# A recurrent layer, sparse attention and routed experts on one core: first stages joined, mask built inside attention

## The edit

load_and_norm and build_mask are gone as blocks. rnn_layer now issues the weights' loads and then x (nine loads; the last waits until the attention products have been read, since the attention weights use the last image's place in x_sb). The weights' scales are found on DVE before it takes the statistics of x, which then run while ScalarE scales and POOL subtracts for the hi and lo parts. Group statistics are finished in two parts, of 28 and 4 images. Attention weights are loaded, centred and multiplied ahead of all else on TensorE. The two triangles of the mask are placed by DMA during the steps. The moved rows (sm) have two buffers, and the last two blocks' guards are placed earlier. The layer norm factors are saved inside rnn_layer, and attention builds the rest of the mask on DVE while the factors are loaded and POOL scales x.

```diff
-def load_and_norm(nc, d, x_sb, scale_cb, shift_cb):
-
-    NLOAD = 8
...
+def rnn_layer(nc, d, x_sb, scale_cb, shift_cb, ln_r, spikes, mask, wa, bqk, wvx, bvx):
...
+    CHUNKS = ((0, 4), (4, 8), (8, 12), (12, 16), (16, 20), (20, 24), (24, 28), (28, 30), (30, 32))
+    EARLY = 28
...
+        other = h_parts[:, 1].rearrange("q a k t b -> q (a k t b)").bitcast(F32)
+        stats = other[:, 0:384].rearrange("p (b h s) -> p b h s", h=2, s=6)
+        mv = other[:, 384:448].rearrange("p (b s) -> p b s", s=2)
+        moments, gn = (other[:, i:i + 64].rearrange("p (a b) -> p a b", a=2) for i in (448, 512))
+        group_mean = other[:, 576:704]
+        t1, t2, gr, vm, e2, halves = (other[:, i:i + B] for i in range(704, 896, B))
+        bn = other[:, 896:904]
+        nb_out = other[:, 904:905]
+        spare = x_sb[:, B - 1, :]
+        w_t = spare[:, 0:3 * C].rearrange("p (k c) -> p k c", k=3)
+        wo, bv_cols, bq_cols = (spare[:, i * C:(i + 1) * C] for i in (3, 4, 5))
+        bq, bk, bv = (spare[:, i:i + 1] for i in range(6 * C, 6 * C + 3))
+        w_mean = spare[:, 6 * C + 4:6 * C + 7]
+        w_copy = spare[:, 7 * C:8 * C]
...
-        sm = st.sb("sm", [B, 3, T])
+        sm = [st.sb(f"sm{p}", [B, 3, T]) for p in range(2)]
...
+        ps_w = [ps_h[0][i][:].rearrange("q g m t b -> q (g m t b)") for i in range(2)]
...
+        NLOADS = 14
+        CONSTS = 6
+        SPLITS = 6
...
             def _(sp):
-                for dst, name in ((w_hh, "L0_conv_w_hh"), (w_ih, "L0_conv_w_ih"), (w_out, "L0_conv_w_out"),
-                                  (mean_w[:], "c_mean")):
+                for dst, name in ((w_in[:], "L0_conv_w_in"), (w_hh, "L0_conv_w_hh"), (w_ih, "L0_conv_w_ih"),
+                                  (w_out, "L0_conv_w_out")):
                     sp.dma_start(dst, d[name]).then_inc(loaded, 16)
+                for i, (b0, b1) in enumerate(CHUNKS):
+                    if b1 == B:
+                        sp.wait_ge(products_read, 4)
+                    sp.dma_start(x_sb[:, b0:b1, :], d["x"][b0:b1].rearrange("b c l -> c b l")).then_inc(x_loaded[i], 16)
                 def move(g):
                     sp.wait_ge(rows_ready, g + 1)
-                    if not isinstance(g, int) or g > 0:
-                        sp.wait_ge(cur_ready, g)
+                    if after(g, 2):
+                        sp.wait_ge(cur_ready, g - 1)
                     for i in range(3):
-                        sp.dma_start(sm[:, i, :], rows[32 * i:32 * i + 1, :, :]
+                        sp.dma_start(sm[g % 2][:, i, :], rows[32 * i:32 * i + 1, :, :]
                                      ).then_inc(rows_moved, 16)
+                for i in range(NQ):
+                    if i:
+                        sp.dma_start(mask[:, i, 0:Q], d["c_tri"][:, 0:Q]).then_inc(tri_placed, 16)
+                    sp.dma_start(mask[:, i, Q + NG:], d["c_tri"][:, Q:]).then_inc(tri_placed, 16)
                 for g in range(NBLK):
                     move(g)
+                sp.wait_ge(ln_written, NBLK)
+                sp.dma_start(d["s_ln"][0], ln_r[:]).then_inc(ln_saved, 16)
                 sp.wait_ge(rows_moved, 48 * NBLK)
+                sp.wait_ge(tri_placed, 16 * (2 * NQ - 1))
+                sp.wait_ge(ln_saved, 16)
...
             @block.tensor
             def _(pe):
+                pe.wait_ge(qkv_loaded, 16 * 7)
+                pe.wait_ge(centred, 3)
+                pe.wait_ge(cols_ready, 2)
+                for n, (out, w, x) in enumerate(((ps_w[0][:, 0:C], w_t[:, 0, :], w_t[:, 1, :]),
+                                                 (ps_w[0][:, C:2 * C], w_t[:, 2, :], wo),
+                                                 (ps_w[0][:, 2 * C:2 * C + 1], w_t[:, 0, :], bk),
+                                                 (ps_w[0][:, 2 * C + 1:2 * C + 2], w_t[:, 1, :], bq))):
+                    nc.tensor.matmul(out, w, x, start=(n == 0), stop=True, skip_group_check=True)
+                nc.tensor.matmul(ps_w[1][:, 0:C], bv_cols, wo, start=True, stop=True, skip_group_check=True)
+                nc.tensor.matmul(ps_w[1][:, C:C + 1], bq_cols, bk, start=False, stop=True,
+                                 skip_group_check=True).then_inc(products, 1)
...
-                pe.wait_ge(setup, SETUP)
+                pe.wait_ge(consts_ready, CONSTS)
+                pe.wait_ge(scales_ready, 1)
+                pe.wait_ge(products_read, 4)
                 for half in range(2):
                     for odd in range(2):
                         last = nc.tensor.matmul(ps_h[half][odd][:].rearrange("q g m t b -> q (g m t b)"),
...
                 last = nc.tensor.matmul(ps_z[:].rearrange("q k n -> q (k n)"), zeros[:, 0:128], zeros[:],
                                         start=True, stop=True)
                 last.then_inc(bits_set, 1)
+                for n, (b0, b1) in enumerate(((0, EARLY), (EARLY, B))):
+                    pe.wait_ge(moments_ready, n + 1)
+                    nc.tensor.matmul(h[n][:, :, b0:b1], group_mean, moments[:, :, b0:b1]).then_inc(group_ready, 1)
+                pe.wait_ge(splits_ready, SPLITS)
...
             def _(act):
-                for dst, name in ((w_in[:], "L0_conv_w_in"), (b_in[:], "L0_conv_b_in"), (gb[:, 0:1], "L0_conv_gamma"),
-                                  (gb[:, 1:2], "L0_conv_beta"), (ws[:], "L1_attn_Ws"), (b_ih[:], "L0_conv_b_ih"),
-                                  (b_hh[:], "L0_conv_b_hh")):
+                for dst, name in ((gb[:, 0:1], "L0_conv_gamma"), (gb[:, 1:2], "L0_conv_beta"), (b_in[:], "L0_conv_b_in"),
+                                  (b_ih[:], "L0_conv_b_ih"), (b_hh[:], "L0_conv_b_hh"), (ws[:], "L1_attn_Ws"),
+                                  (mean_w[:], "c_mean"), (b_out[:], "L0_conv_b_out"), (group_mean, "c_group_mean")):
                     act.dma_start(dst, d[name]).then_inc(loaded, 16)
                 act.dma_start(bs[:], d["L1_attn_bs"].partition_broadcast(B)).then_inc(loaded, 16)
+                act.wait_ge(qkv_loaded, 16 * 7)
+                ach = Chain(act, qkv_step)
+                for k in range(3):
+                    ach.step(nc.scalar.activation(w_copy, w_t[:, k, :], ACT_ID, accum_out=w_mean[:, k:k + 1]))
+                ach.step(nc.scalar.mul(w_mean, w_mean, -1.0 / C))
+                for k in range(3):
+                    nc.scalar.activation(w_t[:, k, :], w_t[:, k, :], ACT_ID, bias=w_mean[:, k:k + 1]).then_inc(centred, 1)
+                act.wait_ge(products, 1)
+                nc.scalar.copy(wa[:], ps_w[0][:, 0:C]).then_inc(products_read, 1)
+                nc.scalar.copy(wvx[:], ps_w[0][:, C:2 * C + 1]).then_inc(products_read, 1)
+                nc.scalar.copy(bqk[:], ps_w[0][:, 2 * C + 1:2 * C + 2]).then_inc(products_read, 1)
+                nc.scalar.copy(bvx[:], ps_w[1][:, 0:C + 1]).then_inc(products_read, 1)
                 act.wait_ge(loaded, 16 * NLOADS)
-                act.wait_ge(setup, SETUP)
+                act.wait_ge(scales_ready, 1)
+                for n, (w, hi, scale) in enumerate(((w_in[:], n_hi, w_scale[:, 0, 5:6]), (w_hh, w_hi, s_all[:, 0:1]),
+                                                                   (w_ih, i_hi, s_in[:, 0:1]), (w_out, o_hi, w_scale[:, 0, 1:2]))):
+                    nc.scalar.activation(hi[:], w, ACT_ID, scale=scale).then_inc(parts_ready, 1)
+                    act.wait_ge(parts_ready, 2 * n + 1)
+                    nc.scalar.activation(w, w, ACT_ID, scale=scale).then_inc(parts_ready, 1)
                 act.wait_ge(bits_set, 1)
+                act.wait_ge(tiles_ready, 2)
                 for n in range(4):
                     act_seed(act, 0, n)
                 act_zseed(act, 0)
+                for i, (b0, b1) in enumerate(CHUNKS):
+                    xs = x_sb[:, b0:b1, :].rearrange("c b l -> c (b l)")
+                    act.wait_ge(stats_done, 2 * b1)
+                    nc.scalar.activation(xs, xs, ACT_ID, bias=b_out[:, 0:1]).then_inc(x_biased, 1)
...
+                ch = Chain(dve, w_step)
+                ch.step(v.tensor_tensor(b_g[:], b_ih[:], b_hh[:], ALU.add))
+                ch.step(v.tensor_tensor(ws_c[:], ws[:], ps_y[:, 0:1], ALU.subtract))
...
+                v.tensor_tensor(s_in[:], s_all[:], w_scale[:, 1, 3:4], ALU.mult).then_inc(scales_ready, 1)
+                nch = Chain(dve, norm_step)
+                def aggregate(i):
+                    b0, b1 = CHUNKS[i]
+                    dve.wait_ge(stats_done, 2 * b1)
+                    for b in range(b0, b1):
+                        v.bn_aggr(mv[:, b, :], stats[:, b]).then_inc(aggr_done, 1)
+                def moments_of(b0, b1):
+                    dve.wait_ge(aggr_done, b1)
+                    v.tensor_copy(moments[:, 0, b0:b1], mv[:, b0:b1, 0])
+                    nch.step(v.tensor_tensor(t1[:, b0:b1], mv[:, b0:b1, 0], mv[:, b0:b1, 0], ALU.mult))
+                    v.tensor_tensor(moments[:, 1, b0:b1], t1[:, b0:b1], mv[:, b0:b1, 1], ALU.add
```

(150 more changed lines are left out.)

153 lines of the change are left out of this document (21 added, 132 removed).

## The computation

```python
x = gn(x)                                     # group norm, 32 groups of 4 channels
# layer 0, with a residual
xn   = batchnorm(x) * gamma + beta            # statistics over all images and tokens
inp  = tanhshrink(seq(xn) @ w_in.T + b_in)    # 256 wide
xg   = inp @ w_ih.T + b_ih + b_hh             # 512 wide
h_t  = tanh(xg_t + h_{t-1} @ w_hh.T)          # 1024 steps, one after the other
y    = x + h @ w_out.T + b_out
# layer 1: attention on layer-normed tokens, masked by a spike gate
cur  = ln(y) @ Ws + bs
mem  = decay * mem + cur;  spk = mem >= 1;  mem = 0 where spk    # 1024 steps, one after the other
mask = (local window 128 | every 64th key | first 4 keys) & any-spike(key)
y    = y + softmax(q k^T / sqrt(128), mask) v @ Wo + bo
# then a layer norm, a gate with top-8 tokens for each of 64 experts, two matmuls for each expert, scatter-add
```

## Baseline

| | |
|---|---|
| median of 3 runs (lowest, highest) | 2991.74 us (2991.05, 3003.78) |
| profiled execution, its own time | 2995.86 us |
| its span in the trace | 2993.6 us |
| PE, DVE, ACT, POOL busy | 92%, 59%, 68%, 26% of the span |
| granted TensorE clock, mean | 0.968 |
| span of load_and_norm, to its last DVE instruction | 0 to 66.4 us |
| weights loaded and prepared, to the first scaled tokens | 66.7 to 95.3 us |
| the 128 blocks of steps and their trailing work | 95.3 to 2042.7 us |
| build_mask | 2043.0 to 2058.5 us |
| attention, route, experts and the store | 2058.8 us to the end |

### Its profile

How to read it: one execution, slowest core, us unless ns; L and a number is a source line. 1 busy time by engine, 2 the same in 40 slices (tenths; PEclk the granted TensorE clock), 3 DMA queues, 4 the chain that set the end, 5 groups by cost and what they waited for, 6 DMA issues and landing times. The chain is left out here.

```text
span 2993.6 us, 152497 instructions
## 1 busy us (share of the span) xinstructions
PE 2756.2 (92%) x64287; PEld 2502.8 (84%) x64287; DVE 1765.9 (59%) x10034; ACT 2021.5 (68%) x6682; POOL 780.5 (26%) x1353
## 2 busy tenths in 40 slices
PE   0699999999999999999999999995999999888675
PEld 0599999999999999999999999994888888788332
DVE  6555555555555555555555555555777777788115
ACT  4477777777777777777777777773887888455000
POOL 0122222222222222222222222221222221232241
PEclk9999999999999999999999999997999999999677
DMA  6000000000000000000000000001111110111677
GB/s 252 3 4 5 5 5 5 5 4 5 4 5 5 5 5 5 5 5 5 5 5 5 5 5 4 5 5 44 36 37 36 36 37 15 39 43 43 225 269 303
DMA packets 62732, 114.98 MB, mean 38 GB/s; under 512 B 25152, under 2 KB 28800, under 8 KB 61920
## 3 DMA queue, kind: packets, MB, share of 16 engines
q1 hardware_dynamic: 51120, 89.20, 8.5%
q0 software_dynamic: 6400, 9.45, 0.9%
q10 hardware_dynamic: 4528, 6.60, 0.6%
HBM read 78.46 MB, written 25.30 MB: 35 GB/s over the span
## 5 line engine op out<-in xcount | busy, mean ns | idle before, releaser
L575 DVE CUSTOM_DVE_ANT_1 h_parts<-ps_ta,h_parts 128x64 f16<-128x64 f32 x1024 | 230.1, 225 | 660.6 <-ACT ps_ta L495 659.9
L493 ACT ACTIVATE h_parts<-ps_ha,z_undo 128x64 f16<-128x64 f32 x1024 | 318.2, 311 | 318.5 <-PE ps_ha L415 282.0
L415 PE MATMUL ps_ha<-h_parts,w_hi 128*128 128x32 f16 x8192 | 519.5, 177 | 0.1
L415 PE MATMUL ps_ha<-h_parts,w_lo 128*128 128x32 f16 x8192 | 514.9, 176 | 0.0
L415 PE MATMUL ps_hb<-h_parts,w_lo 128*128 128x32 f16 x8192 | 514.8, 176 | 0.0
L415 PE MATMUL ps_hb<-h_parts,w_hi 128*128 128x32 f16 x8192 | 514.5, 176 | 0.0
L415 PEld LDWEIGHTS ps_ha<-h_parts,w_hi 128*128 128x128 f16 x8192 | 395.3, 96 | 62.4 <-issue 52.3
L415 PE MATMUL ps_ha<-h_parts,w_hi_s 128*128 128x32 f16 x8192 | 368.8, 176 | 0.5 <-DVE none L575 0.5
L415 PE MATMUL ps_hb<-h_parts,w_hi_s 128*128 128x32 f16 x8192 | 359.6, 176 | 0.0
L415 PEld LDWEIGHTS ps_hb<-h_parts,w_hi 128*128 128x128 f16 x8192 | 349.9, 96 | 0.0
L415 PEld LDWEIGHTS ps_ha<-h_parts,w_lo 128*128 128x128 f16 x8192 | 349.7, 96 | 0.0
(11 more groups left out here) (278 smaller groups left out, 7878.6 us busy)
## 6 DMA issues: line engine op xcount, KB each, us to landing
w<-in_w SPq DMA_DIRECT2D x32, 1024.0 KB, 8.0
x_sb<-in_x SPq DMA_DIRECT2D x8, 2048.0 KB, 22.9
r_b<-s_ln SPq DMA_DIRECT2D x32, 512.0 KB, 3.6
out_y<-x_sb SPq DMA_DIRECT2D x32, 512.0 KB, 14.3
s_wn<-wn POOLq DMA_DIRECT2D x16, 512.0 KB, 3.0
sm<-rows SPq DMA_DIRECT2D x384, 1.0 KB, 2.0
wn_c<-s_wn ACTq DMA_DIRECT2D x11, 512.0 KB, 9.2
wn_c<-s_wn SPq DMA_DIRECT2D x5, 512.0 KB, 8.5
```

What stands on the lines that cost most here:

```text
L415: ins = nc.tensor.matmul(ps_h[half][i][:, p, m % 2, s // 2, :], w[:, k, m * 128:(m + 1) * 128], hx[q][:, k, r, :], start=False, stop=last, ...
L493: nc.scalar.activation(h_hi[p][:, 2 * half:2 * half + 2, s, :], z, ACT.Tanh, scale=z_undo[:, 0:1]).then_inc(hi_ready[half], 1)
L575: nc.vector.tensor_tensor_reduce(h_lo[p][:, 2 * half:2 * half + 2, s, :], h[half][:], h_hi[p][:, 2 * half:2 * half + 2, s, :], H_SCALE, -3 ...
```

## Forecast, written ahead of the run

The time steps, two thirds of the time, stay unchanged; engines waiting in series in three stretches give the gain: 24.5 + 4 + 16 = 44.5 us, so 2947 us, range 2938 to 2956.

## On the chip

The kernel now needs 1.3% less time.

The changed kernel takes 2955.14 us (median of four runs) against 2991.5 us before: ratio 0.9872, 95% interval 0.9842 to 0.9902, 36.4 us less. Beside the kernel before in a later group of runs it took 2958.39 us against 2997.61 us: ratio 0.9871, interval 0.9855 to 0.9887, 39.2 us less. A ratio is not the quotient of the two medians, which is 0.9878 in the first comparison.

The account below looks back on a forecast made before the run.

Parts of the forecast that it names:

- three stretches of serial waiting: Start, end of the time steps and mask stage, where engines wait in series: 24.5 + 4 + 16 = 44.5 us saved.
- the start: Before the time steps: weights load under x, first tokens scaled at 73 us, 22 us earlier, plus 2.5 us from seeds.
- the mask stage: Between last spikes and the factors' load: 16.2 us falls away; counting, bias and adds, about 9 us, fit within 15.4 us.
- the end of the steps: Last three row moves start about 4 us sooner with a second buffer, so the last spikes come 4 us earlier.
- the seeds: On ScalarE at the start: already done by the time tokens are scaled, giving 2.5 us more.
- scales found, statistics begin: At the start, DVE finds the weights' scales before its statistics: at 24 us, range 18 to 32 us.
- statistics with aggregates and moments between: On DVE after the scales: eight times 4.84 us of statistics, with about 3 us of aggregates and moments between.
- closing chain to the first scaled tokens: After the statistics: about 7 us, in which the 28-image pow partly hides, giving scaling at 73 us.
- the mean products of the weights: DVE needs them for the scales; on TensorE they stand behind attention weights' seven loads, centring and six products.
- The way to be slower: POOL's splits slow DVE's statistics; earlier moved rows disturb each block by 0.5 us, 64 us in all: 3011 us; slower 0.01.

## Looking back

### Why the prediction was right, and where its largest term was too large

**The direction and the mechanism.** The prediction was a saving of 44.5 us, to 2947 us with a range of 2938 to 2956 us, from three stretches of serial waiting around time steps that stay as they are. The kernel took 2955.14 us, 36.4 us less, and 39.2 us less in a second comparison. That is inside the range by 0.9 us, which single runs of the same kernel exceed (2954.25 to 2964.57 us), so the mechanism is what was right here and the time stood at the edge. The main cause of the gain is the waiting taken out of the start and the mask stage: up to attention's first masked scores the traces differ by 38.6 us, made of 18.7 us at the start, 15.8 us for the mask stage, 4.0 us at the end of the steps and 0.5 us in them, less 0.5 us given back at the head of attention. With the start alone put back the kernel took 20.8 or 23.7 us more (against the changed kernel's two comparisons), with the mask stage alone 14.4 or 17.2 us more, with the single row buffer alone 4.5 or 7.4 us more. These add up to more than the whole, since two of these kernels lose another 2.2 us at the head of attention and the one with the start put back 3.7 us in the start itself.

**The start: the step that was mis-sized.** The prediction expected 24.5 us here, 22 us to the first scaled tokens and 2.5 us for the seeds. The seeds returned 2.5 us, as said. The first scaled tokens came at 79.05 us and not at 73 us, 16.3 us earlier than before:

| piece | predicted | measured |
|---|---|---|
| scales found, statistics begin | 24 us | 28.1 us |
| statistics with aggregates and moments between | 41.7 us | 43.3 us |
| closing chain to the first scaled tokens | 7 us | 7.6 us |

The largest miss is the first, and its reason was wrong too. The prediction held that DVE would wait for the mean products of the weights, which stand on TensorE behind the attention products. The attention products were finished by about 16.8 us, and TensorE then stood idle for 3.1 us for the last small parameter load, for which DVE had stood idle 18.6 us. That load, 0.1 KB, was issued at 6.1 us and landed 13.7 us later, against 5.2 us in the kernel before, where the weights' loads ran beside it but x did not. With x held back until the parameters were in, it landed in 6.2 us, the scales came at 22.1 us and the first scaled tokens at 73.02 us. That this is the 73 us of the prediction is chance: the scales came 1.9 us earlier than predicted there, and the rest took 2.2 us longer. So the overlap of the weights with x was paid for with about 6 us of late parameters. The Trainium skill's page DMA: Bandwidth & Descriptors, section Queues, rings and completion order, says that each DMA engine takes turns, a packet at a time, between the queues that have work. By that rule small loads would wait on whatever packets of x stand between them. The traces agree in the effect: on ScalarE's queue the time to landing grows from 8.3 us for an early one to 13.7 us for the last while x flows, and goes from 8.4 to 6.2 us when x is held; the turns themselves no run here shows.

From the scales on, DVE is the limit, as the prediction said: when it took the first images' statistics in its idle time before the parameters, the 2.9 us that this filled came back as 3.1 us at the first scaled tokens. The 1.6 us more between the scales and the end of the statistics and the 0.6 us more in the closing chain were estimates set too low; DVE waits 1.2 us in that chain for GpSimd's pow.

**The end of the steps.** The prediction expected 4 us from moving the rows without waiting for the previous block's current. From the last projection product to the last spikes passed 15.7 us before and 11.6 us after, and 15.7 us again with one buffer put back.

**The mask stage.** The prediction expected 16 us, with the rest of the mask, put at 9 us, inside the 15.4 us before it is first read. From the last spikes to the factors' load passed 16.2 us before and 0.4 us after. The mask was complete at about 2032.4 us, 12.6 us after the load, later than the 9 us, yet 3.3 us before its first use. What the 9 us left out is that DVE and GpSimd stopped each other: a copy of 128x1024 that takes 0.69 us by itself took 2.64 us beside GpSimd's scaling, and the second add to the mask took 3.23 us where it took 1.09 us with the order turned. That is 4.1 us of the 12.6. The head of attention lost 0.5 us, in two about equal parts: GpSimd's scaling of the first image starts 4.66 us after the load of the factors is issued and not 4.40 us, and the small copy behind it takes 0.45 us beside DVE and not 0.21 us.

**The way to be slower** that was named, splits on GpSimd that slow the statistics on DVE and row moves that disturb each block, did not occur. Eight statistics took 4.84 us before and 4.79 to 4.83 us beside the splits, and the steps from the first cast to the last projection product took 1927.4 us before, 1927.0 and 1928.5 us after.

**What stays open.** The steps vary by about 2 us between traces, at a granted clock of 1.00 in all of them, and route and the experts (376.7 us in the trace after, 388.5 us in the one with x held back) by up to 12 us, between traces whose code is the same there; why was not tried. It is enough to explain why the medians differ by 36.4 and 39.2 us where the traces give 38.6 us up to attention, but it is not shown to be the reason. The kernels with a part put back were not timed beside the changed kernel, so what a part costs in the medians is known to some 3 us and no better.

### What to carry to other kernels

Where loads are moved under a bulk transfer, ask first which small load the critical engine waits for, and let it land before the bulk is issued: holding x back by 9.9 us made the start 6.0 us shorter here, because the bulk had time to spare behind DVE. Serial work moved from between stages to beside a transfer returns in full only if the engine that carries it is not the one that paces the stage; here DVE found the scales and took the statistics, so every microsecond it idled at the head was a microsecond of the kernel. A wait at a stage's head or end is worth its length on the timeline: the three stretches, read from the traces afterwards, add up to 38.5 us, and the kernel gained 36.4 and 39.2 us. And a part's worth is not what the kernel loses without it: the three parts put back singly cost more than all of them had gained, so read each part's gain between two events of the traces.

### What the runs showed of the hardware that I had not expected

A load of 0.1 KB took 13.7 us to land beside the 2 MB loads of x on another queue. It took 5.2 us in the kernel before and 6.2 us with x held back, where only the weights' loads ran beside it.

DVE's copy and adds and GpSimd's scaling and copies stop each other whole instructions long. In the kernel after, the copy of local_bias took 2.64 us, from shortly after the start of GpSimd's 2.34 us scaling to 0.6 us after its end, and 0.69 us in the mask stage before, where GpSimd was idle:

```profile
2052.50 0.69 DVE L895 COPY local_bias<-key_bias 128x1024 f32<-128x1024 f32 x1
...
2065.71 0.21 POOL L1200 COPY lk<-lk 128x32 f32<-128x32 f32 x1 [0.18 <-POOL lk L1195]
```

Statistics on DVE beside subtractions on GpSimd did not lengthen (4.79 to 4.83 us for eight, 4.84 us before).

With one row buffer, with the start put back and with x held back, the factors landed some 0.3 to 0.4 us later than in the kernel after; then the copy came first (0.69 and 0.70 us), the mask's first add took 2.96 us, and GpSimd's small copies for the first image took 0.99 and 1.14 us instead of 0.45 and 0.28 us, behind DVE's adds. TensorE's first product of attention then started 10.4 us after the factors' load was issued, where it started 8.2 us after it in the kernel after, so a shift of 0.3 to 0.4 us cost 2.2 us. The first masked scores came 18.1 us after that load with one row buffer and with the start put back, 15.9 and 15.8 us in the two traces of the changed kernel. (With x held back it was 17.1 us, though the first product started as late; the granted clock was 1.00 in the last 3.5 us before the scores there, and 0.71 in the last 4.5 us with one row buffer.) The Trainium skill's page SBUF — State Buffer, section SBUF: two separate sides, calls the port pair of the two engines "an exclusive lock, not a bandwidth split". Whichever starts first holds it for the whole instruction: a GpSimd instruction, or one of DVE in a mode that uses both of its ports or with two inputs in SBUF (that one only against a GpSimd instruction that reads SBUF). The traces agree: the loser's length is about its own plus what is left of the other's, as in the copy, 0.69 us plus 2.08 us left of the scaling, which took 2.64 us.
